# Causal attention with a gated feed-forward on 8 cores: diagonal masks on VectorE, x first in the queue, a choice of four tiles for TensorE

### What does this kernel compute?

```python
def layer(x):                                  # x: (8, 2048, 1024) f16
    xn = layernorm(x)
    q = heads((xn @ wq.T + bq) * 64**-0.5)     # 16 heads of 64
    k = heads(xn @ wk.T + bk)
    v = heads(xn @ wv.T + bv)
    attn = softmax(q @ k.T + causal_mask)
    s = unheads(attn @ v) @ wo.T + bo
    g = silu(xn @ weight.T + pooled(xn) @ disha)
    return x + s * g
```

### What does the change do?

The mask moves from GpSimd to VectorE. The queue's order becomes x block 0, constants, x block 1, first half of the V weights, x block 2, second half, x block 3; the identity, the triangle and the K and Q biases, three transfers before, are one; the V and O biases are read as full 128-row arrays and no longer by broadcast. The bias conversion on VectorE has a later place. Transposes and their copies are halved: four chunks by ScalarE, four by VectorE, in the PSUM banks of the scores; V tiles 2 and 3 take the two banks of the attention outputs. TensorE may open any of the next four tiles of the list, and the list and the pace of attention change a little. Three of the last additions go to GpSimd.

```diff
-        for i, token in enumerate([("X", 0), ("EYE",), ("WV", 0, 0), ("X", 1), ("WV", 0, 1), ("X", 2), ("X", 3), ("BV",), ("BQK",),
-                                   ("WQK", 0), ("WQK", 1), ("TRI",), ("WQK", 2), ("WV", 1, 0), ("WV", 1, 1)]):
+        for i, token in enumerate([("X", 0), ("CST",), ("X", 1), ("WV", 0, 0), ("X", 2), ("WV", 0, 1), ("X", 3), ("BV",),
+                                   ("WQK", 0), ("WQK", 1), ("WQK", 2), ("WV", 1, 0), ("WV", 1, 1)]):
...
-PACE = {0: 14.0, 1: 8.0, 2: 7.0, 3: 5.0}
+PACE = {0: 15.0, 1: 8.5, 2: 7.0, 3: 5.0}
+ADD_BY_POOL = (24, 26, 28)
+EARLY = [("V", 2, 0), ("V", 3, 0)]
+WINDOW = 4
...
-        job("DVE", ("BQ",), 0.2, -0.5, ("BQK",))
+        job("DVE", ("BQ",), 0.2, 0.6, ("CST",), ("LNA", 1))
...
-                    job("POOL", ("MASK", u), 0.72, u * 1e-4, ("E", u))
+                    job("DVE", ("MASK", u), 0.25, -2 + u * 1e-4, ("E", u))
...
-        if self.next_tile < len(self.tiles):
-            n = self.next_tile
+        for place, n in enumerate(self.left[:WINDOW]):
             t = self.tiles[n]
             banks = range(6) if self.next_s == len(BS) else range(2)
+            if t in EARLY:
+                banks = [6 + EARLY.index(t)]
...
-                    add(3.5 + k * 0.01, "NEW", (n, k), after, 0.1)
+                    add(3.5 + place * 0.02 + k * 0.002, "NEW", (n, k), after, 0.1)
...
+                elif t[0] == "EVT":
+                    tt = t[1]
+                    dve.wait_ge(s_t, 2 * tt + 2)
+                    dve.tensor_copy(XG[:, tt + 1, 4:8, :].rearrange("p a b -> p (a b)"), psT[2 * (tt % 2) + 1]).then_inc(s_evt[1], 1)
...
+                elif t[0] == "MASK":
+                    u = t[1]
+                    _, tc, p, sc, off = UNITS[u]
+                    if u == 0:
+                        dve.wait_ge(s_con, 16)
+                    dve.wait_ge(s_exp, u + 1)
+                    a = PT[:, u // 2 % NPT, u % 2, :, off:off + NP]
+                    dve.tensor_tensor(a, a, tri2, ALU.mult).then_inc(s_mask, 1)
...
-                elif t[0] == "MASK":
-                    u = t[1]
-                    _, tc, p, sc, off = UNITS[u]
-                    pool.wait_ge(s_exp, u + 1)
-                    a = PT[:, u // 2 % NPT, u % 2, :, off:off + NP]
-                    pool.tensor_tensor(a, a, tri2, ALU.mult).then_inc(s_mask, 1)
+                elif t[0] == "ADD":
+                    m = t[1]
+                    tt, h = m // 2, m % 2
+                    pool.wait_ge(s_om, n_om[m,])
+                    pool.wait_ge(s_xl[tt - 12], 16)
+                    pool.tensor_tensor(out_buffer(m)[:], out_buffer(m)[:], residual(tt)[:, h * 512:(h + 1) * 512],
+                                       ALU.add).then_inc(s_addp, 1)
```

More of the change, by code:

```diff
@@ L62, in tile_order @@
     out = v[0, 0] + kq(0, 0)
-    out += kq(0, 1, 2, 3) + v[0, 1] + kq(0, 4, 5, 6, 7) + v[1, 0] + kq(1, 0, 1)
-    out += mix(kq(1, 2, 3) + v[1, 1] + kq(1, 4, 5, 6, 7), g[0:8]) + v[2, 0] + kq(2, 0, 1)
+    out += kq(0, 1, 2) + v[0, 1] + kq(0, 3, 4, 5, 6, 7) + v[1, 0] + kq(1, 0, 1)
+    out += kq(1, 2) + mix(kq(1, 3) + v[1, 1] + kq(1, 4, 5, 6, 7), g[0:8]) + v[2, 0] + kq(2, 0, 1)
     out += mix(kq(2, 2, 3) + v[2, 1] + kq(2, 4, 5, 6, 7), g[8:10]) + mix(g[10:GSPLIT] + v[3, 0], []) + kq(3, 0, 1)
@@ L67, in tile_order @@
     return out
-PACE = {0: 14.0, 1: 8.0, 2: 7.0, 3: 5.0}
-NLAST = 8
+PACE = {0: 15.0, 1: 8.5, 2: 7.0, 3: 5.0}
+ADD_BY_POOL = (24, 26, 28)
+EARLY = [("V", 2, 0), ("V", 3, 0)]
+WINDOW = 4
 def chunks(t):
@@ L92, in __init__ @@
         self.number = {}
-        self.held = [None] * 6
+        self.held = [None] * 8
         self.open = []
-        self.next_tile = self.next_s = self.next_pv = 0
+        self.next_s = self.next_pv = 0
+        self.left = list(range(len(self.tiles)))
         self.chunks = 0
@@ L111, in side_work @@
         sizes = {"X": 0.25, "XR": 0.25, "XT": 0.5, "WV": 0.5, "WQK": 0.5, "WL": 0.25, "WO": 2.0, "D2": 0.25,
-                 "EYE": 0.03, "BV": 0.25, "BQK": 0.01, "TRI": 0.03, "BO": 0.25, "STO": 0.25}
+                 "CST": 0.15, "BV": 0.3, "BO": 0.25, "STO": 0.25}
         self.sizes = sizes
-        for i, token in enumerate([("X", 0), ("EYE",), ("WV", 0, 0), ("X", 1), ("WV", 0, 1), ("X", 2), ("X", 3), ("BV",), ("BQK",),
-                                   ("WQK", 0), ("WQK", 1), ("TRI",), ("WQK", 2), ("WV", 1, 0), ("WV", 1, 1)]):
+        for i, token in enumerate([("X", 0), ("CST",), ("X", 1), ("WV", 0, 0), ("X", 2), ("WV", 0, 1), ("X", 3), ("BV",),
+                                   ("WQK", 0), ("WQK", 1), ("WQK", 2), ("WV", 1, 0), ("WV", 1, 1)]):
             job("SP", token, 0.45, i)
@@ L139, in side_work @@
         for tt in range(NTT):
-            job("DVE", ("STAT", tt), 1.62, 0.5 if tt < 4 else 20 + tt, ("X", tt), *([("LNA", tt - 2)] if tt >= 2 else []),
-                *([("Q", tt // 4 - 1, 2 + tt % 4)] if tt >= 8 else []))
+            late = [("Q", tt // 4 - 1, 2 + tt % 4)] if tt >= 8 else []
+            job("DVE", ("SA", tt), 0.7, 0.5 if tt < 4 else 20 + tt, ("X", tt), *([("LNA", tt - 2)] if tt >= 2 else []), *late)
+            job("DVE", ("STAT", tt), 0.95, 0.5 if tt < 4 else 20 + tt, ("SA", tt))
             if tt < 4:
@@ L146, in side_work @@
             job("DVE", ("LNA", tt), 0.6, 0 if tt < 4 else 19 + tt, ("LNR" if tt < 4 else "RSTD", tt),
-                *([("T", tt - 2) if tt - 2 < 4 else ("XT", tt - 2)] if tt >= 2 else []))
+                *([("T", tt - 2, 1) if tt - 2 < 4 else ("XT", tt - 2)] if tt >= 2 else []))
             if tt < 4:
-                job("ACT", ("EVT", tt), 1.05, 0, ("T", tt))
-        job("ACT", ("SET",), 1.3, 1, ("EVT", 3), ("LNR", 3))
-        job("DVE", ("BQ",), 0.2, -0.5, ("BQK",))
+                job("ACT", ("EVT", tt, 0), 0.62, 0, ("T", tt, 0))
+                job("DVE", ("EVT", tt, 1), 0.62, 0, ("T", tt, 1))
+        job("ACT", ("SET",), 1.3, 1, ("EVT", 3, 0), ("LNR", 3))
+        job("DVE", ("BQ",), 0.2, 0.6, ("CST",), ("LNA", 1))
         job("DVE", ("D2H",), 0.7, 21, ("D2",))
@@ L190, in side_work @@
                     job("DVE", ("OM", m), 0.72, n * 1e-3, t, ("GM", i, j), ("EV", "Q", 3, 7))
-                    job("DVE", ("ADD", m), 0.72, n * 1e-3, ("OM", m), ("XR", i))
+                    if m in ADD_BY_POOL:
+                        job("POOL", ("ADD", m), 1.25, 4 + m * 1e-3, ("OM", m), ("XR", i))
+                    else:
+                        job("DVE", ("ADD", m), 0.72, n * 1e-3, ("OM", m), ("XR", i))
     def ready(self, after):
@@ L218, in tile_needs @@
         kind, i, j = t
+        half = ec // 4
         if kind == "V":
-            return [("EVT", i) if i < 4 else ("XT", i), ("WV", j, ec // 4)]
+            return [("EVT", i, half) if i < 4 else ("XT", i), ("WV", j, half)]
         if kind in "KQ":
-            return [("EVT", x) if x < 4 else ("XT", x) for x in range(4 * i, 4 * i + 4)] + [("WQK", 8 * i + j)]
+            return [("EVT", x, half) if x < 4 else ("XT", x) for x in range(4 * i, 4 * i + 4)] + [("WQK", 8 * i + j)]
         if kind == "G":
-            return [("EVT", i) if i < 4 else ("XT", i), ("WEFF", 2 * ECH - 1)]
+            return [("EVT", i, half) if i < 4 else ("XT", i), ("WEFF", 2 * ECH - 1)]
         e = ec - (i >= 12)
@@ L238, in pe_choices @@
         taken = {self.bank[x] for x, _ in self.open}
[L239 to L243, removed]
+        n, half = divmod(self.number.get("T", 0), 2)
+        if n < 4:
+            add(0, "T", (n, half), [("LNA", n), ("CST",)] + ([("EVT", n - 2, half)] if n >= 2 else []), 0.1)
         b = self.next_s
@@ L261, in pe_choices @@
                 after.append(("N4", 8 * tc + p - 1))
+            elif b == 0:
+                after += [("EV",) + t for t in EARLY]
             add(2, "PV", b, after, 0.2)
@@ L273, in pe_choices @@
                         after.append(self.held[k])
-                    if k >= 2:
+                    if 2 <= k < 6:
                         after.append(("E", len(UNITS) - 1))
@@ L277, in pe_choices @@
                         c = (t[1] - 1) // 4
-                        after += [x for x in kq(c, *range(8))] + [("V", t[1] - 1, h) for h in range(2)]
-                    add(3.5 + k * 0.01, "NEW", (n, k), after, 0.1)
+                        after += [x for x in kq(c, *range(8))] + [(w, t[1] - 1, h) for w in "VG" for h in range(2)]
+                    add(3.5 + place * 0.02 + k * 0.002, "NEW", (n, k), after, 0.1)
         return out
@@ L284, in pe_run @@
         if what == "T":
[L285 to L292, removed]
+            o.append(("T",) + on)
+            self.number["T"] = 2 * on[0] + on[1] + 1
+            self.free["PE"] = start + 0.31
+            self.done[("T",) + on] = start + 0.5
         elif what == "S":
             o.append(("S", on))
-            us = 0.1
+            us = 0.11
             for u, _, off in BS[on][2]:
@@ L298, in pe_run @@
                 self.done["S", u] = start + us + 0.15
-            self.free["PE"] = start + us + 0.1
```

(106 more changed lines are left out.)

### What did one profiled run look like?

The page is one execution under the profiler, slowest core; times in us unless marked ns, Lnnn a source line. Parts: engine busy times, 40 slices in busy tenths (PEclk is TensorE's granted clock), DMA queues, the critical chain, the costliest instruction groups (busy, mean ns, idle before and its releaser), DMA issues.

```text
span 503.7 us, 19086 instructions; the slowest of 8 cores (501.3 to 503.7 us)
## 1 busy us (share of the span) xinstructions
PE 478.6 (95%) x7772; PEld 213.6 (42%) x7772; DVE 277.0 (55%) x563; ACT 304.0 (60%) x382; POOL 98.7 (20%) x160
## 2 busy tenths in 40 slices
PE   4799999899999999899999999999999999999996
PEld 3344544334534453344434444443434344334363
DVE  3467778656556563635435424424334277686777
ACT  2456372456456637676687667677776777766720
POOL 0036152033213220222211221020202202112020
PEclk9799999999999999999999999999999999999999
DMA  7989653413134103312510011110005042333214
GB/s 182 274 209 221 149 150 128 147 46 99 30 86 127 44 13 109 95 43 62 152 44 2 3 45 43 44 43 3 10 16 203 18 146 102 117 117 128 82 69 168
DMA packets 30486, 47.44 MB, mean 94 GB/s; under 512 B 15040, under 2 KB 15040, under 8 KB 30272
## 3 DMA queue, kind: packets, MB, share of 16 engines
q1 hardware_dynamic: 30400, 46.22, 31.3%
HBM read 34.67 MB, written 8.39 MB: 85 GB/s over the span
## 4 chain that ended last, share of the span: by engine, by line
PE 82%; DVE 8%; issue 4%; DMA 2%; SPq 1%; ACT 1%; DVEq 1%; POOL 0%; ACTq 0%; POOLq 0%
PE PSF L671 48%; PE PSS L683 14%; PE PSO L705 14%; PE PSR L711 6%; DMA bqk<-bqk 2%; DVE X L835 1%; DVE T L821 1%; DVE R L851 1%; DVE QA L855 1%; PE PSS L671 1%; DVE XG L781 1%; DVE S L831 1%; SPq L524 0%; SPq L520 0%; DVE R L843 0%
## 5 line engine op out<-in xcount | busy, mean ns | idle before, releaser
L883 ACT ACTIVATE PT<-PSS 128x1024 f16<-128x1024 f32 (+1 forms) x320 | 270.1, 893 | 135.6 <-PE PSS L683 133.0
L924 POOL TENSOR_TENSOR PT<-PT,tri_sb 128x256 f16<-128x256 f16 x128 | 88.8, 705 | 361.5 <-ACT PT L883 360.7
L671 PE MATMUL PSF<-XG,wqk 128*32 128x512 f16 x2048 | 129.9, 380 | 1.6 <-DVE XG L781 0.7
L705 PE MATMUL PSO<-PT,V 128*32 128x512 f16 (+3 forms) x1280 | 88.9, 350 | 3.9 <-DVE QA L855 2.7
L683 PE MATMUL PSS<-QA,KT 64*128 64x512 f16 (+3 forms) x640 | 87.0, 349 | 2.0 <-DVE QA L774 0.8
L671 PEld LDWEIGHTS PSF<-XG,wqk 128*32 128x32 f16 x2048 | 57.6, 96 | 52.6 <-issue 14.3
L671 PE MATMUL PSF<-wv_sb,XG 128*32 128x512 f16 x1024 | 69.0, 392 | 6.1 <-ACT XG L875 2.8
L671 PE MATMUL PSF<-Weff,XG 128*32 128x512 f16 x1024 | 66.4, 380 | 0.5 <-DVE XG L781 0.4
L711 PE MATMUL PSR<-PT,ones 128*32 128x512 f16 (+3 forms) x640 | 60.9, 347 | 0.0
L671 PE MATMUL PSF<-wo_sb,QA 128*32 128x512 f16 x928 | 57.8, 380 | 0.7 <-DVE QA L855 0.4
L705 PEld LDWEIGHTS PSO<-PT,V 128*32 128x32 f16 x1280 | 29.3, 95 | 51.9 <-issue 36.3
(11 more groups left out here) (52 smaller groups left out, 250.7 us busy)
## 6 DMA issues: line engine op xcount, KB each, us to landing
wqk<-wqk SPq DMA_DIRECT2D x32, 512.0 KB, 3.7
out<-xb SPq DMA_DIRECT2D x32, 256.0 KB, 2.1
xin<-x SPq DMA_DIRECT2D x28, 256.0 KB, 3.8
wbuf<-wT SPq DMA_DIRECT2D x16, 256.0 KB, 4.1
wv_sb<-wv SPq DMA_DIRECT2D x4, 512.0 KB, 10.1
wo_sb<-wo SPq DMA_DIRECT2D x1, 2048.0 KB, 9.1
XG<-x SPq DMA_DIRECT2D x4, 256.0 KB, 4.4
D<-disha SPq DMA_DIRECT2D x2, 256.0 KB, 11.9
```

The lines of the kernel that those rows point to most:

```text
L671: ins = pe.matmul(ps(n)[QW * q:QW * q + QW, :], l[:, QW * q:QW * q + QW], r, start=ec == 0, stop=ec == chunks(TILES[n]) - 1)
L705: pe.matmul(PSO[QW * q:QW * q + QW, off:512], V[:, sc, c:c + QW], PT[:, slot, i, q // 2, off:512], start=head and i == 0, stop=tail and i ...
L883: act.activation(PT[:, b % NPT, i, :, off:512], PSS[:, 2 * i:2 * i + 2, off:512], AF.Exp, bias=-2.0, scale=0.125).then_inc(s_exp, 1)
L924: pool.tensor_tensor(a, a, tri2, ALU.mult).then_inc(s_mask, 1)
```

### How fast was the old version?

| | us |
|---|---|
| time, median of 3 runs (504.6 to 506.19) | 504.82 |
| time of the profiled execution | 505.26 |
| its span on the slowest core | 503.7 |
| TensorE busy | 478.6 |
| ScalarE busy | 304.0 |
| VectorE busy | 277.0 |
| GpSimd busy | 98.7 |
| TensorE busy from 0 to 24 us | 13.8 |
| TensorE busy from 24 to 496 us (of 472) | 461.2 |
| TensorE's last matmul ends at | 499.6 |

### What did the forecast say?

TensorE was taken to bound the kernel, busy 478.6 of 503.7 us, so only its holes could be won. Terms 4.0 + 2.0 - 0.5 gave 5.5 us less: 499.3 us, range 495.0 to 502.6.

### What happened to the run time?

New time over old: 1.0039, so close to no change.

The changed kernel took 507.36 us (median of 7 runs, 506.78 to 508.0), beside 505.48 us for the kernel before (median of 7, timed beside it). The ratio is 1.0039, with a 95% interval of 1.0024 to 1.0053: slower by about 2 us, where 499.3 us was forecast.

The account below looks back on a forecast made before the run.

Parts of the forecast that it names:

- The start: Before about 21 us: early biases and x ahead of weights move two V tiles into idle time, winning 3.5 to 4.5 us.
- A choice among four tiles: Middle of the kernel: other chunks fill some of TensorE's waits for the gate's bank and normalised output, winning about 2 us.
- The masks on VectorE: VectorE: 0.25 to 0.35 us per mask, 32 to 45 us more on 277 busy; evictions queued behind masks give back 0.5 us.
- The strongest way to the other side: VectorE's order: 128 masks each hold back evictions and normalisations 0.1 us, 12.8 against 6 gained, about 511 us; slower 0.06.
- Additions on GpSimd at the end: End of the kernel: TensorE works to 499.6 us and VectorE waits for it, so these win nothing.

### Why was the prediction wrong?

**The main cause.** The change is 2 us slower because the normalisation of token block 7 slid from 54 to 83 us on VectorE, past the moment when TensorE has only tiles left that need it. TensorE then stands almost still from 79.7 to 88.1 us: attention waits 3.4 us for a normalised output with no other work to fill the time, and the next V tile waits 3.6 us for block 7's transpose. This hole takes back more than the change wins. With nothing altered in the changed kernel but the rank of the statistics and the normalisation of blocks 4 to 7, it took 498.80 us instead of 507.36: the hole was worth 8.6 us. And in the kernel before, with its masks on GpSimd and nothing altered but that block 7's normalisation waits for a later piece of VectorE's work, block 7's transpose slid to 89.89 us, the same two waits of TensorE appeared (4.4 and 2.8 us), and the time rose from 505.21 to 515.27 us.

The traces show where the 8.6 us lie. From 80 to 100 us TensorE idled 6.9 us in the changed kernel and 0.2 us with the early normalisation, a difference of 6.7. The V tile of 32 matmuls that starts at 88.08 us took 3.61 us at a granted clock of 0.50, where one of the same form took 1.91 us at 21.82 us, at 1.00: 1.7 more. Together this is 8.4 us. The two traced executions differ by 7.3 us (506.81 and 499.56), because the one with the early normalisation started its first K matmul 0.6 us earlier but idled 1.9 us more from there to 80 us, most of it in one stall of 1.6 us from 24.4 us on for which the profile names no releaser.

**What made block 7 late.** Each engine's order is fixed when the program is built, and among ready work the higher rank goes first. The masks got the highest rank of VectorE; the normalisation of blocks 4 to 7 had the lowest of the work that waited there, and was now cut into smaller pieces between which other work could step in. No rank said that block 7 has a date, about 79 us, when the tiles that do without it run out. With the masks back on GpSimd and all else changed, block 7's transpose was issued at 61.96 us and the time was 498.95 us; with the masks alone moved it was issued at 67.43 us and the time was 503.29 us, 0.4% under that of before. So it took the masks together with something else in the change. Which of the rest (the split statistics, the new start, the list, the pace) was needed for it, no run shows.

How much slack there had been, the trace of the kernel before shows:

```profile
54.57 1.24 SPq L549 DMA_TRANSPOSE XG<-xn  x1
```

This is block 7's transpose, which landed 4.7 us after its issue. The V tiles of blocks 4 to 7, 128 matmuls, run from 75.73 us on among the attention, and the last 32 of them, which read block 7, start at about 83 us. The slack was some 24 us.

The class `Plan` has times of its own, which need no chip, and they gave a warning. In them block 7's normalisation ends at 48.8 us for the kernel before and at 78.6 us for the changed one, and the last engine is done at 481.2 and at 488.4 us. With the statistics of a block in one piece again and all else changed it ends at 57.9 us; with only the masks moved and the statistics cut in the kernel before, at 61.8 us. By the plan, then, the cut is needed, and the masks with the cut are not enough. These are figures of the plan; neither of the last two kernels was run.

**Step by step.**

- *The start was to win 3.5 to 4.5 us, with the biases early and x ahead of the weights.* On the median core it did: the first K matmul came at 20.7 us instead of 24.9, 4.1 us. On the slowest core, which sets the time, it came at 23.55 instead of 26.29, 2.7 us; there TensorE waited 2.2 us for V weights, 1.2 us before. V tiles 2 and 3 had been priced at 3.3 us by a row of 32 matmuls that ends with the window at 24 us. They are 64, and took 5.3 us from 21.16 us on, part of it at a granted clock of 0.50; with the masks alone moved the same 64 took 3.64 us at 1.00. So the price was near the mark by luck.
- *A choice among four tiles was to win 2 us of the waits in the middle.* The sum held. TensorE idled 10.8 us between its first K matmul and its last matmul in the kernel before, 8.7 us with the masks back on GpSimd and all else changed, and 8.6 us with the masks on VectorE and the early normalisation. The share of the choice of tiles was not separated from that of the new list and pace.
- *The masks on VectorE were to give back 0.5 us through late evictions.* This is the step that failed: the change with its masks took 507.36 us and without them 498.95, so they gave back 8.4 us. The mask itself was sized well, 286 ns where 250 to 350 were estimated, and the load fits: VectorE is busy 300 of 505 us. But only the load and the evictions were counted. The question that decides was not asked: which work of VectorE has the lowest rank, and when does TensorE need it? The trace of before had the answer: block 7's normalisation with a slack of some 24 us, on an engine that was 68 to 77% busy from 40 to 80 us.
- *The strongest way to the other side was 128 masks that each cost TensorE 0.1 us, some 511 us in all.* The form was wrong. With the masks alone moved the kernel before took 503.29 us instead of 505.37; the loss was one hole.
- *Additions on GpSimd at the end were to win nothing.* The last matmul ends 4.1 us before the end of the span before (499.6 of 503.7) and 4.2 us after (501.1 of 505.3).

With the hole removed by rank alone the kernel took 498.80 us, 0.5 us from the forecast of 499.3: 6.6 us under the 505.37 of the kernel before beside it, where 5.5 had been summed.

### What carries over to other kernels?

When work moves onto an engine with a fixed order, ask what that engine does last, by rank, and by when another engine needs it; spare time in the sum says nothing about that date. Where the order comes from a model, print the model's own time for such work before and after. Background work whose result has a date needs a rank that brings it in before that date. A change that wins little or loses may hide a gain behind one hole: compare busy time stretch by stretch first. Here the rank of one piece of background work was worth 8.6 us of 507.

### What did the runs show of the hardware?

A hole costs more than its idle time. TensorE's granted clock was 1.00 from 80 to 84 us of the changed kernel; after the two waits, 3.4 us up to 83.2 and 3.6 us up to 88.1 with little work between, it was 0.50 from 85 to 91 us, the first 3 us of the new work included. Stretches of the changed kernel:

```profile
86.00:88.00 2.00, 0.00 (x0) 0.00 (x0) 1.82 (x6) 0.00 (x0) 0.00 (x0) 0.50 1.22 254
88.00:90.00 2.00, 1.92 (x20) 0.91 (x24) 0.96 (x2) 0.00 (x0) 0.00 (x0) 0.50 0.61 207
90.00:91.00 1.00, 1.00 (x12) 0.37 (x8) 0.00 (x0) 0.00 (x0) 0.00 (x0) 0.50 0.39 125
```

A granted clock of 0.50 is 1.2 GHz, the lower of the two levels. The Trainium skill, in "TensorE: Matmul & The Clock Gate", Part 1 on the HAM clock gate, gives the clock gate two states, an idle one at 1.2 GHz and a busy one at 2.4 GHz. The trace agrees: every single microsecond of the changed kernel from 78 to 100 us shows 0.50 or 1.00, but for the two in which it switches (0.88 and 0.71). The start of the kernel before shows the low level too: its granted clock was 0.50 from 22 to 24 us on the traced core, in the middle of V tiles 2 and 3, after waits of 0.7, 1.8 and 0.7 us from 14.8 us on. Two of its eight cores show 1.00 over the whole first 24 us.

VectorE's work took longer while GpSimd did the masks. The small copies of the row sums into S in the first attention block took 250 ns each with the masks on GpSimd and 165 ns with the masks alone moved to VectorE; the normalisations took 634 and 536 ns. The other traces go the same way: 195 to 298 and 550 to 630 ns in two more kernels with the masks on GpSimd, 164 to 165 and 535 to 542 ns in two more with them on VectorE. The median copy of the kernel before took 167 ns and the longest 681, where a mask on GpSimd took 705. The kernel before and then the kernel with the masks alone moved, groups by shape:

```profile
L743 DVE TENSOR_SCALAR xn<-xin,mv,rstd 128x1024 f16<-128x1024 f16 x16 | 10.1, 634 | 5.3 <-POOL rstd L918 3.7 <-ACT rstd L869 1.6
...
L831 DVE COPY S<-T 32x16 f32<-32x16 f32 x32 | 8.0, 250 | 0.7 <-DVE T L821 0.3
```

```profile
L744 DVE TENSOR_SCALAR xn<-xin,mv,rstd 128x1024 f16<-128x1024 f16 x16 | 8.5, 536 | 1.6 <-ACT rstd L878 1.6
L840 DVE COPY S<-T 32x16 f32<-32x16 f32 x32 | 5.3, 165 | 0.3
```

The Trainium skill, in "SBUF — State Buffer", section "Who interferes with whom", says that `copy` and `tensor_scalar` of VectorE can take a pair of ports that VectorE shares with GpSimd, and that whoever has it blocks the other for a whole instruction. These rows agree with it in direction; that it is the ports was not isolated.
